# Three edits to the opening of a two-layer transformer kernel: waits per tile, four row slots, a later modulation group

## The edit

In the modulation, the weights of the first two chunks come in two transfers, and each half's products wait for its own. The first projection waits for each k tile of `h` alone. Batch 1's rows get four slots of their own, at the place of `qt`'s second half and `kt`. The last group of pieces (two chunks) is loaded, multiplied (in bank 6) and turned into rows in iteration 0, at steps 18 to 23. The rows of the first group are taken at step 17, and are stored behind those pieces and two further loads.

```diff
@@ -578,7 +578,7 @@
-        return k if q == 0 else k % 2 if q == 1 else 0
+        return k if q < 2 else 0
@@ -756,12 +756,14 @@
     s_part = at("s_part", 158720, [P, 2, D])
-    s_rows = at("s_rows", 158720, [P, D])
-    s_gate = at("s_gate", 160768, [P, D])
-    s_mag = at("s_mag", 162816, [P, D])
+    s_sil1 = at("s_sil1", 101376, [P, KT, 32])
+    s_rows = at("s_rows", 111616, [P, D])
+    s_gate = at("s_gate", 113664, [P, D])
+    s_mag = at("s_mag", 115712, [P, D])
     s_piece = [at(f"s_piece{n}", o, [P, w]) for n, (o, w) in enumerate(
         [(84992 + 8192 * k, 2048) for k in range(KT)] + [(117760, 2048), (125952, 2048), (150528, 2048), (177664, 2048)] +
-        [(185856, 1024), (189952, 1024), (84992, 1024), (89088, 1024)])]
+        [(117760 + 4096 * k, 1024) for k in range(KT)])]
+    s_hh1 = at("s_hh1", 68608, [P, KT, 2, S], F32R)
     sel = c.sb("sel", [P, B])
@@ -770,7 +772,7 @@
     norm.single = B - 1
-    first = FirstNorm(c, None, ident, None, None, res.tmp, None, 0, h_gqa, hh=hh, rows=B, share=norm)
+    first = FirstNorm(c, None, ident, None, None, res.tmp, None, 0, h_gqa, hh=hh, slots=KT, rows=B, share=norm)
@@ -794,8 +796,9 @@
     s_zero, s_const, s_h0 = c.sem("zeroed"), c.sem("constants"), c.sem("h0_stored")
-    s_c, s_e, s_chain, s_sil_out, s_wma, s_x = (
-        c.sem(n) for n in ("c", "c_exp", "mod_chain", "sil", "wm_a", "x_in0"))
+    s_c, s_e, s_chain, s_sil_out, s_x = (
+        c.sem(n) for n in ("c", "c_exp", "mod_chain", "sil", "x_in0"))
+    s_wma = [c.sem(f"wm_a{z}") for z in range(2)]
     s_x1_in, s_x2_in, s_x3_in = (c.sem(n) for n in ("x_in1", "x_in2", "x_in3"))
@@ -919,14 +922,15 @@
     FIRST_T_AT, FIRST_STATS_AT = 6, STEPS - TT
-    PIECE_AT, ROWS_AT = (10, 18, 24), (15, 23, 29)
+    PIECE_AT, ROWS_AT = (10, 18, STEPS + 18), (17, 23, STEPS + 23)
+    MOD_BANK = (0, 1, 6)
     MOD_GROUPS = (((0, 2), (0, 3), (0, 4), (0, 5)), ((1, 0), (1, 1), (1, 2), (1, 3)), ((1, 4), (1, 5)))
...
         first.x = first.xn = xs[q]
-        first.hh = h[:, :, :, :].rearrange("p z k s -> p k z s") if q == 0 else hh
+        first.hh = h[:, :, :, :].rearrange("p z k s -> p k z s") if q == 0 else s_hh1 if q == 1 else hh
         first.banks = bank[2:6] if q < 2 else [bank[6], bank[7]] * 2
@@ -988,7 +992,9 @@
             load_x(0, s_x)
-            sp.dma_start(s_wm[:, :, :], layers[0][1][:, 0:2 * D].rearrange("(k p) n -> p k n", p=P)).then_inc(s_wma, 16)
+            for z in range(2):
+                sp.dma_start(s_wm[:, :, z * D:(z + 1) * D],
+                             layers[0][1][:, z * D:(z + 1) * D].rearrange("(k p) n -> p k n", p=P)).then_inc(s_wma[z], 16)
             load_raw_qkv(0)
@@ -999,24 +1005,22 @@
             hold(sp, s_mpart, 2, fl.s_tick)
-            for n in range(2 * KT - 1, 2 * KT + 2):
-                load_piece(n)
+            load_piece(2 * KT - 1)
             hold(sp, first.s_t, KT, fl.s_tick)
...
             first.sp_store(sp, first_of(1), 1)
-            hold(sp, s_used, 1, fl.s_tick)
-            for n in range(2 * KT + 2, 3 * KT):
-                load_piece(n)
             first.stored(sp, 1)
...
             sp.dma_start(h[:, :, :, :].bitcast(F32), h_gqa(1)).then_inc(s_h, 16)
-            store_rows(0)
-            hold(sp, s_used, KT, fl.s_tick)
+            hold(sp, s_used, KT + 2, fl.s_tick)
+            for n in range(2 * KT, 3 * KT):
+                load_piece(n)
             load_x(3, s_x3_in)
             load_raw_o(0)
+            store_rows(0)
             for it in range(-1, ITS + 1):
@@ -1054,10 +1058,11 @@
                     store_rows(1)
-                    store_rows(2)
-                    hold(sp, s_used, 3 * KT, fl.s_tick)
+                    hold(sp, s_used, 2 * KT, fl.s_tick)
                 if it in (0, 1):
                     first.sp_store(sp, first_of(it + 2), it + 2)
+                if it == 0:
+                    store_rows(2)
                 if 0 <= it and it + 2 < ITS:
@@ -1216,6 +1221,9 @@
                 act.wait_ge(s_tr, NT * i + n + 1)
+                if n >= NQT and i == 0 or n == 0 and i == 1:
+
+                    first.stored(act, 1)
                 src = bank[6 if ("t", n) in SIDE[6] else 7]
@@ -1428,7 +1436,9 @@
                     dve.wait_ge(s_mout, 16 * sum(len(m) for m in MOD_GROUPS[0:g]))
-                ins = dve.tensor_copy(s_rows[:, :], bank[(0, 1, 0)[g]][:, :])
+                if g == 1:
+                    dve.tensor_copy(s_sil1[:, :, :], s_sil[:, 1, :, :]).then_inc(s_sil_out, 1)
+                ins = dve.tensor_copy(s_rows[:, :], bank[MOD_BANK[g]][:, :])
                 ins.then_inc(s_mcopy, 1)
@@ -1501,6 +1511,9 @@
                         dve.wait_ge(first.s_t, KT * B)
+                    if g == KT + 1:
+
+                        dve.wait_ge(s_mout, 16 * 10)
                     fl.dve_lo(dve, g, output_of(g))
@@ -1532,8 +1545,8 @@
                         first.dve_split(dve, first_of(1), gs - FIRST_T_AT - 2)
-                    if gi == -1 and gs in ROWS_AT:
-                        mod_rows(ROWS_AT.index(gs))
+                    if gs + STEPS * (gi + 1) in ROWS_AT:
+                        mod_rows(ROWS_AT.index(gs + STEPS * (gi + 1)))
                     nrm, q = norm_job(gi)
@@ -1632,6 +1645,9 @@
                     kind, n = SIDE[b][at_job]
+                    if b == 6 and it == 0 and kind not in ("q", "n"):
+                        pe.wait_ge(s_mcopy, len(MOD_GROUPS))
+                        return
                     if kind == "n" and it in (0, 1):
@@ -1674,8 +1690,8 @@
                 if kind in ("q", "kv"):
-                    if (kind, n, k) == ("q", 0, 0) and i == 0:
-                        pe.wait_ge(first.s_lo, KT)
+                    if (kind, n) == ("q", 0) and i == 0:
+                        pe.wait_ge(first.s_lo, k + 1)
                     elif (kind, n, k) == ("q", 0, 0):
@@ -1815,8 +1831,8 @@
                 pe.wait_ge(s_sil_out, 1)
-                pe.wait_ge(s_wma, 16)
                 for z in range(2):
+                    pe.wait_ge(s_wma[z], 16)
                     for k in range(KT):
@@ -1833,9 +1849,10 @@
                 if k == 0 and g == 2:
-                    pe.wait_ge(s_mcopy, 1)
+                    pe.wait_ge(first.s_h, KT * 3)
+                    pe.wait_ge(s_sil_out, 2)
                 for j, (l, _) in enumerate(MOD_GROUPS[g]):
-                    mm = pe.matmul(bank[(0, 1, 0)[g]][32 * j:32 * j + 32, :], s_sil[:, l, k, :], s_piece[n][:, j * D:(j + 1) * D],
+                    mm = pe.matmul(bank[MOD_BANK[g]][32 * j:32 * j + 32, :], s_sil1[:, k, :] if g == 2 else s_sil[:, l, k, :], s_piece[n][:, j * D:(j + 1) * D],
                                    start=(k == 0), stop=(k == KT - 1))
@@ -1845,7 +1862,7 @@
-                    pe.wait_ge(s_mcopy, len(MOD_GROUPS))
+                    pe.wait_ge(s_mcopy, 2)
                     pe.wait_ge(first.s_h, 2 * KT)
@@ -1897,8 +1914,8 @@
                     for g in range(len(MOD_GROUPS)):
-                        if gi == -1 and 0 <= gs - PIECE_AT[g] < KT:
-                            mod_piece(g, gs - PIECE_AT[g])
+                        if 0 <= gs + STEPS * (gi + 1) - PIECE_AT[g] < KT:
+                            mod_piece(g, gs + STEPS * (gi + 1) - PIECE_AT[g])
                 if gap_at(step) is not None:
...
                         heads_side(-1, AHEAD + gap_at(step), k)
```

## The computation

```
mod = (silu(L0_c) @ L0_wmod).reshape(4, 6, 1, 512)          # chunks 0..5 of layer 0
sa, ca, ga, sb, cb, gb = ...
ga = (2 * (ga >= 0) - 1) * maximum(abs(ga), 0.25)           # the same for gb
h = layernorm(x) * (1 + ca) + sa
x = x + ga * attention(h)            # RoPE, 32 query heads, 8 key/value heads, causal softmax
h = layernorm(x) * (1 + cb) + sb
x = x + gb * L0_second_block(h)      # 16 heads of 32, causal
mod = (silu(L1_c) @ L1_wmod)...      # chunks 0..5 of layer 1, the same steps
x = x + ga * L1_attention(layernorm(x) * (1 + ca) + sa)
x = x + gb * L1_mlp(layernorm(x) * (1 + cb) + sb)          # weights looked up in a table of 16
```

## Baseline

| | before |
|---|---|
| median of 3 runs | 2533.99 us (2533.1 to 2535.69) |
| profiled execution, its own time | 2538.1 us |
| its span in the profile | 2536.1 us |
| mean granted TensorE clock | 0.978 |
| PE / PEld busy | 2406.8 us (95%) / 1629.8 us |
| DVE / ACT / POOL busy | 1754.9 us / 1212.6 us / 843.4 us |
| bytes moved | 238.34 MB, mean 94 GB/s |
| chain that ended last | PE 71%, DVE 17%, issue 5%, DMA 3%, ACT 2% |

### Its profile

The page is one execution under the profiler, slowest core; times in us unless marked ns, Lnnn a source line. Parts: engine busy times, 40 slices in busy tenths (PEclk is TensorE's granted clock), DMA queues, the critical chain, the costliest instruction groups (busy, mean ns, idle before and its releaser), DMA issues.

```text
span 2536.1 us, 43160 instructions
## 1 busy us (share of the span) xinstructions
PE 2406.8 (95%) x13984; PEld 1629.8 (64%) x13984; DVE 1754.9 (69%) x4221; ACT 1212.6 (48%) x3463; POOL 843.4 (33%) x1251
## 2 busy tenths in 40 slices
PE   5889999999999999987899999999999999999996
PEld 3556666666666666654666666566666666788885
DVE  5677888887787778879377877868787877312222
ACT  2355444544444544445356657675666656211111
POOL 2333344444444434432144444443333434000000
PEclk9899999999999999998999999999999998999998
DMA  9234221222232212222222122322212242701101
GB/s 346 95 109 110 101 75 68 93 76 101 84 109 84 101 63 73 80 92 79 100 97 101 51 81 93 117 68 80 101 41 91 70 172 81 278 34 71 38 17 38
DMA packets 101613, 238.34 MB, mean 94 GB/s; under 512 B 19688, under 2 KB 23784, under 8 KB 96784
## 3 DMA queue, kind: packets, MB, share of 16 engines
q1 hardware_dynamic: 101392, 235.60, 26.2%
HBM read 155.28 MB, written 80.30 MB: 93 GB/s over the span
## 4 chain that ended last, share of the span: by engine, by line
PE 71%; DVE 17%; issue 5%; DMA 3%; ACT 2%; POOL 1%; SPq 0%; DVEq 0%; ACTq 0%; POOLq 0%
PE bank L1655 32%; PE bank L233 13%; PE bank L249 8%; PE bank L272 8%; PE bank L665 5%; DVE lay_lut_w L648 4%; PE bank L237 3%; DVE lay_nmax L287 3%; DVE lay_pt L319 2%; DMA h_work<-lay_hh 2%; DVE lay_eq L631 1%; ACT lay_w L334 1%; PE bank L477 1%; PE bank L1704 1%; DVE lay_x L385 1%
## 5 line engine op out<-in xcount | busy, mean ns | idle before, releaser
L347 POOL TENSOR_SCALAR lay_w<-lay_w,lay_rs 128x128 f32<-128x128 f32 (+3 forms) x1024 | 680.9, 674 | 1235.5 <-DVE lay_rs L300 1235.2
L334 ACT ACTIVATE lay_w<-bank,lay_nmax 128x128 f32<-128x128 f32 (+3 forms) x1024 | 542.7, 530 | 802.2 <-DVE lay_nmax L287 782.4
L287 DVE TENSOR_REDUCE lay_nmax<-bank 128x1 f32<-128x128 f32 (+3 forms) x1024 | 493.2, 483 | 296.4 <-PE bank L237 292.5
L249 PE MATMUL bank<-all_ident,lay_w 128*128 128x128 f32 x2560 | 458.9, 279 | 24.1 <-DVE lay_pt L319 11.3
L648 DVE SCALAR_TENSOR_TENSOR lay_lut_w<-lay_eq,lay_lut,lay_lut_w 128x528 f32<-128x528 bf16 x480 | 406.7, 847 | 1.7
L249 PEld LDWEIGHTS bank<-all_ident,lay_w 128*128 128x128 f32 x2560 | 305.3, 143 | 76.5 <-issue 35.0
L317 ACT ACTIVATE lay_pt<-bank 128x128 f32<-128x128 f32 (+3 forms) x768 | 320.9, 418 | 64.9 <-PE bank L249 64.7
L233 PE MATMUL bank<-lay_kt,lay_qt 64*128 64x128 f32 (+3 forms) x1024 | 261.1, 491 | 22.9 <-ACT lay_w L334 21.8
L233 PE MATMUL bank<-lay_m_kt,lay_m_qt 32*128 32x256 f32 (+3 forms) x1024 | 252.0, 483 | 11.1 <-ACT lay_w L334 10.2
L1655 PE MATMUL bank<-lay_f_h,lay_f_w 128*128 128x512 f32 (+1 forms) x1056 | 256.0, 395 | 0.0
L1655 PEld LDWEIGHTS bank<-lay_f_h,lay_f_w 128*128 128x128 f32 (+1 forms) x1056 | 196.0, 187 | 43.6 <-issue 0.6
(11 more groups left out here) (157 smaller groups left out, 2998.0 us busy)
## 6 DMA issues: line engine op xcount, KB each, us to landing
h_work<-lay_hh SPq DMA_DIRECT2D x60, 512.0 KB, 3.0
lay_h<-h_work SPq DMA_DIRECT2D x15, 2048.0 KB, 8.0
x_work<-lay_x SPq DMA_DIRECT2D x24, 1024.0 KB, 4.7
lay_x<-x_work SPq DMA_DIRECT2D x24, 1024.0 KB, 5.9
w_work<-lay_lut_w SPq DMA_DIRECT2D x32, 528.0 KB, 3.1
lay_f_w<-w_work SPq DMA_DIRECT2D x11, 1536.0 KB, 11.8
lay_m_h<-h_work SPq DMA_DIRECT2D x8, 2048.0 KB, 8.0
lay_lut_w<-in_idx_dram SPq DMA_DIRECT2D x32, 264.0 KB, 2.8
```

Of the source, the lines that this page charges most:

```text
L249: mm = pe.transpose(self.bank[self.TURNED[u % len(self.TURNED)]][:, to * P:(to + 1) * P], self.w[:, u % self.WR, m * P:(m + 1) * P], self. ...
L287: dve.tensor_reduce(self.nmax[:, u % self.SMALL:u % self.SMALL + 1], self.scores(u)[:, 0:n * P], AX, ALU.max, negate=True).then_inc(self.s ...
L334: act.activation(self.w[:, u % self.WR, 0:n * P], self.scores(u)[:, 0:n * P], ACT.Exp, bias=self.nmax[:, k:k + 1], accum_out=self.sums[:, ...
L347: pool.tensor_scalar(w, w, self.rs[:, k:k + 1], 1.0, ALU.mult, ALU.mult).then_inc(self.s_norm, 1)
```

## On the chip

New time over old: 1.0016, so close to no change.

The changed kernel took 2539.38 us (median of 20 runs, 2533.83 to 2543.91) against 2535.44 us for the kernel before (20 runs, 2532.3 to 2541.91): ratio 1.0016, interval 1.0009 to 1.0023. It is slower by about 4 us, where a gain of 1 us was forecast.

The account below looks back on a forecast made before the run. The prediction took the chain before attention's first row maximum, and iteration 0 behind it, as what the change acts on. Opening gain 0.5 to 3 us, iteration 0 cost 1 to 4; near zero, likeliest gain 1 us: 2533.0 us, range 2526 to 2540.

Parts of the forecast that it names:

- this mechanism: Opening, transfer queue: first group's row stores queue behind about 6.3 MB, so the net gain is 0.5 to 3 us, not 10.
- the sign: Whole kernel: a gain of 1 us at the likeliest; faster by over 0.2% 0.32, within 0.2% 0.48, slower 0.20.
- the start of the queue: Opening: transfers ahead of the row stores counted from 56 us, 2 us to start, stores landing at 73.5 to 76 us.
- The second group's row pass and the four statistics: After the stores land, before attention's first row maximum: 4 us for the row pass and 2.6 us for the statistics.
- the first maximum: End of the opening: attention's first row maximum comes at 80 to 82.5 us, against 82.89 us before.
- the four slots: Batch 1's rows: remove the 9.29 us store wait; with rows behind the last RoPE, transposes start near 57, not 63.87 us.
- this edit: First group's rows taken behind the last RoPE: with the four slots, first transposes start near 57 us; no separate size.
- Halving the first weight load: First modulation weights: half of the 3.58 us of products goes ahead, up to 1.8 us, say 1.5.
- the wait tile by tile: First projection: frees nothing, since VectorE is still at batch 1's norm when that projection is done.
- Iteration 0: Moved work returns: 4 us of VectorE, 3.8 us of TensorE, a wait for batch 2's last tile; charged 1 to 4 us.
- The strongest way to the other side: Stores land after 76 us, nothing hides in iteration 0; first maximum stays at 82.9, moved work costs 6 us: 2540 us.

## Looking back

### Why the prediction missed

The main cause of the measured loss is the order of the transfers. The first group's row stores are issued behind four weight pieces, x3 and the output weights, 4 MB; they landed at 77.9 us, VectorE waited 14.02 us for them, and TensorE stood for 9.35 us ahead of the first scores. With the stores issued ahead of those loads and nothing else altered the kernel took 2530.02 us, ratio 0.9974 (0.9965 to 0.9983) in place of 1.0016: about 10 us for one moved line. The last of the stores was issued at 64.93 us in place of 69.41, and landed 2.5 us later in place of 8.4. The rest of the change, with the row pass that it puts into iteration 0 at a cost of about 4 us, is a gain of about 6 us.

The prediction had this mechanism and got the sign wrong by the size of its terms. 2539.38 us lies at the edge of its range of 2526 to 2540 us, but the forecast was a gain of 1 us and the change lost 4. Point by point:

- **The step that failed: the start of the queue.** It said that the stores would queue behind about 6.3 MB, counted from 56 us, and land at 73.5 to 76 us. They landed at 77.9 us. From the issue of the reload of h to the landing it had allowed 17.5 to 20 us, and 18.7 us were measured (59.2 to 77.9), so the rate was right. The reload was issued at 59.2 us and not at 56: it waits in the code for the fourth key/value projection, and was issued 1.9 us after that projection's start in each profile of the changed code (57.30 and 59.18 us in the changed kernel; 56.44 and 58.32 us with the old opening and the stores issued first). In the kernel before it was issued at 60.86 us, because it waited 1.5 us more for a store of batch 1's rows. So the change could move it by 1.7 us, and the prediction had moved it by about 5. The second group's row pass and the four statistics then took 6.4 us, where 6.6 were forecast, and the first maximum came at 84.4 us in place of 80 to 82.5, behind the 82.9 us of the kernel before.
- The start was put too early because of what was said of the four slots: that they remove a wait of 9.29 us for a store, and that with the rows taken behind the last RoPE the transposes can start near 57 us. The wait went, but little of it had reached TensorE, which had projections and pieces of its own beside it: TensorE stood for 1.61 us ahead of the fourth key/value projection, which began at 57.49 us before and 57.30 us after. The transposes need that projection and its RoPE, and started at 59.9 us. With batch 1's rows in two slots again, and the stores issued first, ScalarE waited 4.30 us and the ratio was 0.9977 in place of 0.9974, no difference. A chain of waits does not show the TensorE work that went on beside it.
- What moved the transposes, from 63.87 to 59.91 us, was in the main the first row pass standing behind the last RoPE. With the pass put back ahead of it, and the stores issued first, TensorE stood for 4.04 us in place of 0.91 and the ratio went from 0.9974 to 0.9997, about 5 us. The prediction named this edit, and gave it no term of its own.
- Halving the first weight load was to give 1.5 us. In the changed kernel the products ended 1.2 us sooner than before and the 16 transposes behind them took 3.68 us in place of 1.96, so the modulation columns came 0.5 us later. With both opening edits undone, and the stores issued first, the ratio was 0.9981 against 0.9974, with intervals that overlap, so no gain is shown. That the wait tile by tile frees nothing was forecast, and the trace agrees: VectorE reached the first RoPE at 35.6 us, with the projection long done.
- Iteration 0 was charged 1 to 4 us, with the likeliest case in the middle. The traces show 3.6 to 4.2 us for it, the whole row pass: VectorE is idle at times there, but the pass stands between two row maxima, and each step waits for its own. TensorE's 5.5 us of products (3.60 us of them at the lower clock) cost nothing visible; the kernel before had a pause of TensorE of 3.10 us at that place. With the group's products and row pass nearly left out, and the stores issued first, the kernel took 2526.92 us, ratio 0.9958 against 0.9974, with intervals that overlap.
- The strongest way to the other side had been named as just these two, stores landing after 76 us and nothing hidden in iteration 0, at 2540 us; 2539.38 us were measured. It is partly luck that the total is so near: the first maximum came 1.5 us behind the 82.9 us taken there, and the moved work cost about 4 us and not 6.

On the queue: with one order of issue the small stores landed 8.4 us after the last of them was issued (69.41 to 77.9 us), with the other 2.5 us after it (64.93 to 67.4 us). The Trainium skill, in "DMA: Bandwidth & Descriptors", section "Queues, rings and completion order", says that each DMA engine takes the descriptors of a ring in ring order; the traces agree, as far as two orders of issue can show it.

On the clock: the traces show 70 to 80 us at a granted clock of 0.50 after TensorE had gone idle, and the 12 products behind it in 4.81 us where the same 12 take 3.0 us at 1.00. The Trainium skill, in "TensorE: Matmul & The Clock Gate", section "What's actually happening", says that the clock follows how busy TensorE has been of late, and has two levels. The trace agrees: 1.2 GHz in this stretch, and 2.4 GHz around it.

### What to carry to other kernels

When transfers are moved in one queue, list for each small store that an engine waits for how many bytes are now issued ahead of it; a few KB that gate a buffer go first, and bulk loads that are needed later go behind them. A wait on the chain of waits is worth its length only if the engine that sets the end has no work of its own beside it: compare that engine's own pause and the start of its next instruction, not the wait (here 9.29 us of wait, 1.61 us of pause). When a time is forecast for a transfer, find what its issue waits for, and take the start from there. Work moved out of an idle prologue costs its full length where it lands between two links of a chain that is served in order, even on an engine that is busy for 60% of the stretch; work that lands in a pause of its engine, as the moved products did, costs nothing visible.

### What the runs showed of the hardware that was not expected

An earlier start of TensorE was paid back in most profiles by what came behind it. In the changed kernel half of the first products began at 10.66 us, with a pause of 0.70 us before the other half, and the 16 transposes behind them took 3.68 us; with all of the products in one stretch before them they took 1.96 us in the kernel before, and 2.45 us with the opening edits undone. Of six profiles with the same opening the transposes took 3.64 to 3.68 us in four, and 2.46 and 2.49 us in two, and in those two the fourth key/value projection began at 55.3 and 55.4 us in place of 57.1 to 57.3. So the same opening code can differ by 2 us from one execution to the next, and what decides it was not found. Later the first projection ended sooner, the pause before the second grew from 3.73 to 6.31 us, and the 12 products of the second took 5.49 us in the changed kernel in place of 4.61.

Two kernels with the same work can differ by 1.5 us at one place for the clock alone: between the 22nd and 23rd pair of score products the changed kernel lost 1.5 us behind a pause of 2.51 us (mean granted clock 0.88 from 176 to 190 us), where the kernel before had a pause of 2.53 us at the same place and kept its clock (1.00). Two single profiles of this kernel should not be compared more finely than these 1.5 to 2 us.

Issuing was slow while the transfers were backed up: one 8 KB store took SyncE 2.25 us to issue behind 4 MB (3.13 us in the run with the third group's work nearly left out), and 0.33 us where only the reload was ahead.
